# A two-layer decoder on one Trainium2 core: GpSimd's large clearing waits for the second normalised row, and ScalarE calls its table on a constant column at the start

## The chip, the cores and the metric

The kernel runs on one core of one Trainium2 chip. The metric is device microseconds (us) of one execution; a time given for a kernel is the median of several executions. A core has five engines that work beside each other and wait for each other through semaphores: TensorE (PE in the profile; its weight loads are PEld), VectorE (DVE), ScalarE (ACT), GpSimd (POOL) and SyncE (SP), which here issues every DMA.

## The reference, cut to what matters

The input x is 16 sequences of 112 positions with 256 channels. Six blocks follow one another, each adding to x what it makes of a layer-normalised x. The change lies in the first few microseconds of the first block.

```python
def reference(x, ctx_1024, mask, ...):            # x: (16, 112, 256)
    x = x + L0_attn(layernorm(x), Wq, bq, Wk, bk, Wv, bv, Wo, bo)
    x = x + L0_xattn(layernorm(x), ctx_1024, ctx_1024, mask, W_out)
    x = x + L0_ffn(layernorm(x), ...)
    x = x + L1_attn(layernorm(x), ...)
    x = x + L1_xattn(layernorm(x), ctx_1024, ctx_1024, ...)
    x = x + L1_ffn(layernorm(x), ...)
    return x

def L0_attn(x, Wq, bq, Wk, bk, Wv, bv, Wo, bo):   # linear attention, 16 heads of 64
    Q, K = phi(x @ Wq + bq), phi(x @ Wk + bk)     # phi(t) = elu(t) + 1
    V = x @ Wv + bv
    # causal: every position sums over itself and what is ahead of it
    out = num / (den + 1e-6)
    return out @ Wo + bo
```

The function phi(t) is exp(t) for negative t and t + 1 otherwise; the kernel computes it as max(min(exp(z - 1), 1), z) with z = t + 1.

## The kernel before, in words

The program of each engine is written out by hand, in the order in which the engine runs it, and `wait_ge` puts an engine to sleep until a semaphore has a value. No scheduler moves anything. The 16 sequences ("rows" from here on, numbered 0 to 15; row b is a tile of 112 partitions by 256 elements in X) go through the first block in eight pairs p.

The opening, in the order in which the work depends on itself:

- SP issues the DMAs in one list: rows 0 and 1 of x (L379), a part of the constants, the two bias columns, Wq, the rest of the constants, Wk, bv, Wv (the weights by a helper, L371), rows 2 to 15 of x in one transfer (L388), Wo, bo and so on.
- VectorE normalises rows 0 and 1, one after the other: statistics (L246), their aggregation (L1455), then, when GpSimd has made the reciprocal deviation from them (`ln_rstd`, L251 and L253), a subtraction and a multiplication in one instruction (`ln_apply`, L260), which counts the semaphore xn up by one for each row. Then it adds 1 to the bias columns (L1634).
- GpSimd runs its own `phase_a(b)` for b = 0, 1, 2, ...: `ln_rstd` of row b, from b = 2 on the addition of bo to row b - 2 (L1097), and at b = 1 a list of clearings that prepare buffers of the second block: a memset of 128 x 3008 elements of the tile area (L1099), then six small ones in Y_room (L1100 to L1106).
- TensorE transposes both rows (`normed(0)`, L265, four instructions) when xn stands at 2.
- ScalarE copies the four transposes from PSUM into SBUF (its `normed(0)`, L1233). This copy is its first activation; the compiler puts the load of its function table ahead of it.
- TensorE multiplies with Wq and Wk in eight groups of eight recorded matmuls (L272); for each group VectorE adds the bias (L1498), ScalarE makes the exponential (L1222), and VectorE takes the minimum and maximum (L1506). Then come the scores (L583), which VectorE masks (L1489, two at a time), the values (L272 again, with bv added by VectorE in L1512), and the weighted sums (L535, L541). Ahead of the first masking VectorE waits for the DMA of rows 2 to 15, since it normalises row 2 in between.

```python
                if p == 0:
                    dve.wait_ge(ld["x"].sem, 16)
                    dve.wait_ge(ld["a2"].sem, 32)
                    dve.wait_ge(ld["cst"].sem, 16)
                masked(0, 0)
                masked(0, 1)
```

What the clearings prepare is read only by the second block, some 300 us later; the first DMA that waits for them stands behind three rounds of `reciprocals` on SP. Matmuls called `keep_busy` stand at the places between blocks.

Of the kernel before, what the change touches and what calls it, by code (L numbers as in the profile page):

```python
# [29 lines left out]
ACT = mybir.ActivationFunctionType  # L30
# [108 lines left out]
def decoder_kernel(nc, T, out):  # L139
    ctx = ExitStack()  # L140
    with ctx:
        def sb(name, shape, dt=F32):
            return ctx.enter_context(nc.sbuf_tensor(name, shape, dt))

        def sems(prefix, names):
            return {n: Counter(ctx.enter_context(nc.semaphore(f"{prefix}_{n}")), 0) for n in names.split()}
# [19 lines left out]
        minus_one = sb("minus_one", [P, 1])  # L166
# [4 lines left out]
        def xb_(b, lo=0, hi=D):  # L171
            return X[:, bass.ds(b * D + lo, hi - lo)]
# [36 lines left out]
        def take(parts, n, pattern=None, **dims):  # L209
            a = area[0:parts, top[0]:top[0] + n]  # L210
            top[0] += n
            assert top[0] <= AREA
            return a.rearrange(pattern, **dims) if pattern else a
# [8 lines left out]
        A = sems("A", "mv pc xn xb xt xte pg pj ex ph sg sm ds nd chain den rd sc bc nm wd xu")  # L222
# [25 lines left out]
        def ln_rstd(s, b, n_pc):  # L248

            nc.gpsimd.wait_ge(s["mv"].sem, s["mv"].at(b + 1))  # L250
            nc.gpsimd.tensor_tensor(rstd[:, 0:1], mv[:, 1:2], kcol[:, 1, 0:1], ALU.add).then_inc(s["pc"].sem, 1)  # L251
            nc.gpsimd.wait_ge(s["pc"].sem, s["pc"].at(b * n_pc + 1))
            nc.gpsimd.tensor_tensor(rstd[:, 1:2], rstd[:, 0:1], kcol[:, 0, 0:1], ALU.pow).then_inc(s["pc"].sem, 1)  # L253
# [28 lines left out]
        a_z, a_e = take(P, 2 * 4 * S, "p (g n) -> p g n", g=2), take(P, 2 * 4 * S, "p (g n) -> p g n", g=2)  # L282
# [784 lines left out]
        def _(pool):  # L1067
# [23 lines left out]
            def phase_a(b):  # L1091
                if b < B:
                    ln_rstd(A, b, 2)
                if b > 1:
                    pool.wait_ge(A["xn"].sem, A["xn"].at(b - 1))
                    pool.wait_ge(ld["bo"].sem, 16)
                    g_.tensor_tensor(xb_(b - 2), xb_(b - 2), bo0, ALU.add).then_inc(A["xb"].sem, 1)  # L1097
                if b == 1:
                    g_.memset(area[:, B_OWN + 2 * QUAD * SCP:B_OWN + 4 * QUAD * SCP], 1.0).then_inc(pre["bx"].sem, 1)  # L1099
                    g_.memset(b_cv[1][:, :, :, HD:HD + 1], 1.0)  # L1100
                    for t in b_nb:
                        g_.memset(t, 0.0)
                    g_.memset(b_xs[:, :], 0.0).then_inc(pre["bx"].sem, 1)
                    pool.wait_ge(pre["bx"].sem, 2)
                    g_.memset(b_xs.rearrange("s (h c) -> s h c", h=H)[:, :, HD + 1:HD + 2], 16.0).then_inc(pre["bx"].sem, 1)

            for b in range(B + 2):
                phase_a(b)
# [106 lines left out]
        def _(act):  # L1215
            a_ = nc.scalar
# [13 lines left out]
            def normed(p):  # L1230
                act.wait_ge(A["xt"].sem, A["xt"].at(p + 1))
                act.wait_ge(A["pg"].sem, A["pg"].at(12 * (p - 1)))
                a_.activation(a_xnT[p % 2].rearrange("p k (i s) -> p i k s", i=2),  # L1233
                              pb[7][:, 0:4 * S].rearrange("p (i k s) -> p i k s", i=2, k=KT), ACT.Copy).then_inc(A["xte"].sem, 1)

            act.wait_ge(pre["m1"].sem, 3)
            normed(0)
            for p in range(B // 2):
                phase_a(p)
# [764 lines left out]
```

## Time and profile before

| | |
|---|---|
| time, median of 3 executions | 1403.35 us (1402.88 to 1403.44) |
| the profiled execution, its time | 1402.48 us |
| the same execution, span from first to last instruction | 1400.4 us |
| mean granted TensorE clock | 0.987 |
| TensorE matmuls busy | 1333.6 us, 95% |
| VectorE busy | 738.0 us, 53% |
| ScalarE busy | 499.6 us, 36% |
| GpSimd busy | 286.4 us, 20% |

The span and the profiled execution's own time differ by 2.1 us, which lie outside the first and last instruction. Every row of the trace belongs to the profiled execution, so sums are made against 1402.48 us; the median of the three executions is 0.87 us above that. Shares are of the span; an engine that is busy half the time can still be what everything waits for in one place.

### The profile page before, as it was taken

Reading aid. Unit: us, or ns where it says so; the run is one execution under the profiler, and the core shown is the slowest. Engines: PE = TensorE matmul, PEld = TensorE weight load, DVE = VectorE, ACT = ScalarE, POOL = GpSimd, SP = SyncE. Lnnn points to the kernel's source line nnn. Section 1 sums busy time; section 2 is a strip of 40 time slices with the busy share of each in tenths; the row PEclk is TensorE's granted clock in tenths of the full one; section 3 lists DMA queues with packets and bytes.
Section 4 is the critical chain, followed back from the end, with each engine's and each line's share of the span. In section 5 each row is a group of like instructions: output and inputs, shape, how many; then the busy total and the mean of one; then the engine's idle time right before and its main releaser. Section 6 shows DMA issues by size and latency. Waiting matters only on the chain.

```text
span 1400.4 us, 30973 instructions
## 1 busy us (share of the span) xinstructions
PE 1333.6 (95%) x12381; PEld 922.9 (66%) x12381; DVE 738.0 (53%) x1715; ACT 499.6 (36%) x972; POOL 286.4 (20%) x380
## 2 busy tenths in 40 slices
PE   6999999988999999899988999999999899999996
PEld 5777888754666665467664575665757676777764
DVE  5666666654666664477743122020112555678886
ACT  2111111102555555356645223121221444444444
POOL 2000000102211221688724000000001100224431
PEclk9999999997999999999999999999999999999999
DMA  7212211102222220012200200000000000000001
GB/s 208 60 42 54 43 31 31 30 24 52 61 48 66 53 54 7 1 59 67 70 12 1 56 1 1 0 0 0 0 0 1 3 4 3 13 17 16 16 6 54
DMA packets 46995, 44.34 MB, mean 32 GB/s; under 512 B 14512, under 2 KB 43552, under 8 KB 46864
## 3 DMA queue, kind: packets, MB, share of 16 engines
q1 hardware_dynamic: 46864, 42.49, 11.9%
q8 instruction: 95, 1.56, 0.5%
q14 instruction: 36, 0.29, 0.1%
HBM read 38.95 MB, written 2.78 MB: 30 GB/s over the span
## 4 chain that ended last, share of the span: by engine, by line
PE 87%; ACT 4%; issue 3%; DVE 3%; POOL 2%; DMA 0%; ACTq 0%; DVEq 0%; POOLq 0%
PE banks L272 48%; PE banks L736 7%; PE banks L715 4%; PE banks L911 3%; PE banks L853 3%; PE banks L866 3%; PE banks L906 3%; PE banks L265 2%; PE banks L847 2%; PE banks L583 2%; PE banks L752 2%; ACT area L1280 2%; PE banks L541 2%; PE banks L894 2%; ACT area L1357 1%
## 5 line engine op out<-in xcount | busy, mean ns | idle before, releaser
L1620 DVE TENSOR_REDUCE Y_room<-banks 112x2 f32<-112x750 f32 x128 | 115.4, 936 | 85.9 <-PE banks L715 85.9
L1716 DVE TENSOR_REDUCE area<-banks 112x8 f32<-112x896 f32 x96 | 100.2, 1086 | 77.1 <-PE banks L853 77.1
L1280 ACT ACTIVATE area<-banks,Y_room 125x896 f32<-125x896 f32 x96 | 96.7, 1007 | 97.0 <-PE banks L736 87.1
L1357 ACT ACTIVATE area<-banks 112x896 f32<-112x896 f32 x96 | 82.8, 914 | 121.1 <-PE banks L911 121.1
L272 PE MATMUL banks<-room,area 128*112 128x256 f32 (+1 forms) x384 | 120.7, 465 | 3.8 <-issue 3.4
L1856 DVE SCALAR_TENSOR_TENSOR X<-banks,area,X 112x192 f32 (+1 forms) x64 | 26.5, 417 | 160.0 <-PE banks L272 160.0
L736 PE MATMUL banks<-room,area 64*125 64x224 f32 x768 | 100.0, 379 | 6.9 <-ACT area L1280 5.7
L272 PE MATMUL banks<-area,room 128*128 128x224 f32 x512 | 103.5, 362 | 2.0 <-ACT area L1233 2.0
L1413 ACT ACTIVATE room<-banks 128x448 f32<-128x448 f32 x72 | 39.2, 544 | 181.8 <-PE banks L272 181.8
L272 PEld LDWEIGHTS banks<-area,room 128*128 128x128 f32 x512 | 97.8, 194 | 4.6 <-ACT area L1233 2.3
L272 PE MATMUL banks<-room,l 128*128 128x448 f32 x256 | 97.9, 540 | 0.0
L251 POOL TENSOR_TENSOR rstd<-mv,kcol 112x1 f32<-112x1 f32 x32 | 6.1, 192 | 437.4 <-DVE mv L1455 437.4
L272 PEld LDWEIGHTS banks<-room,area 128*112 128x112 f32 x384 | 67.9, 182 | 41.1 <-issue 27.8
L736 PEld LDWEIGHTS banks<-room,area 64*125 64x125 f32 x768 | 65.7, 186 | 33.6 <-ACT area L1280 23.1
L1151 POOL TENSOR_TENSOR area<-area,kcol 112x32 f32<-112x32 f32 x16 | 87.2, 5451 | 1.3
L1222 ACT ACTIVATE area<-area,minus_one 128x448 f32<-128x448 f32 x64 | 42.8, 668 | 115.8 <-DVE area L1498 115.8
L265 PE MATMUL banks<-cst,area 112*128 112x112 f32 x416 | 65.5, 269 | 19.0 <-DVE area L260 10.7
L265 PEld LDWEIGHTS banks<-cst,area 112*128 112x128 f32 x416 | 46.8, 143 | 51.8 <-issue 45.1
L272 PEld LDWEIGHTS banks<-room,l 128*128 128x128 f32 x256 | 48.5, 190 | 47.6 <-issue 47.6
L1181 POOL MEMSET area<- 112x16 f32 x1 | 0.1, 125 | 318.5 <-DVE X L1856 318.5
L272 PEld LDWEIGHTS banks<-dn,room 128*112 128x112 f32 x384 | 62.6, 177 | 3.1 <-issue 3.1
L1498 DVE TENSOR_TENSOR area<-banks,bqk 128x448 f32<-128x448 f32 x64 | 39.9, 623 | 46.9 <-PE banks L272 39.8
(233 smaller groups left out, 2473.7 us busy)
## 6 DMA issues: line engine op xcount, KB each, us to landing
area<-den_scratch SPq DMA_DIRECT2D x32, 224.0 KB, 3.8
Y_room<-in_ctx SPq DMA_DIRECT2D x16, 375.0 KB
area<-in_ctxT SPq DMA_DIRECT2D x64, 93.8 KB
l<-in_l SPq DMA_DIRECT2D x2, 1024.0 KB, 5.2
room<-in_ctxT SPq DMA_DIRECT2D x16, 112.0 KB, 2.2
out<-X SPq DMA_DIRECT2D x16, 112.0 KB, 1.9
X<-in_x SPq DMA_DIRECT2D x1, 1568.0 KB, 21.9
room<-in_Wq SPq DMA_DIRECT2D x1, 1024.0 KB, 6.1
```

The costliest lines, as they stand in the source:

```text
L265: last = nc.tensor.transpose(dst[:, k * parts:(k + 1) * parts], src[:, k * P:(k + 1) * P], ident[0:parts, 0:parts])
L272: last = nc.tensor.matmul(dst, a, w, start=(k == 0), stop=(k == len(lhs) - 1))
L715: last = T3.matmul(pb[r][0:S, 0:SC], b_q[w][o:o + HD + 2, k, r % 2, :], b_ctx[w][o:o + HD + 2, k, 0:SC], start=True, stop=True)
L736: last = T3.matmul(pb[4 + e][0:KC, 2 * i * S:2 * (i + 1) * S], b_ctx[w][o:o + 2 * SLOT, k, c * KC:(c + 1) * KC], b_q[w][o:o + 2 * SLOT, k, ...
L853: last = T3.matmul(pb[2 + j][0:S, c:c + S], c_qd[g % 3][o:o + SLOT, k, e, :], c_kT[g % 3][o:o + SLOT, k, :], start=False, stop=(k == 1 and ...
L866: last = T3.matmul(pb[6][SLOT * a:SLOT * a + HD + 1, t * S:(t + 1) * S], c_v[n % 2][:, 4 * t + a, :], c_pT[:, c:c + S], start=True, stop=True,
L1151: g_.tensor_tensor(c_r[n % 2], c_r[n % 2], kcol[:, 0, :], ALU.pow).then_inc(W["r"].sem, 1)
L1222: a_.activation(a_e[:, g % 2, :], a_z[:, g % 2, :], ACT.Exp, bias=minus_one[:, :]).then_inc(A["ex"].sem, 1)
L1280: a_.activation(b_pT[g][:, c, :, :], banks[0:KC, 4:6, 0:QN], ACT.Exp, bias=b_bias[v][:, c:c + 1]).then_inc(Bs["ex"].sem, 1)
L1357: a_.activation(c_pT[:, i * 8 * S:(i + 1) * 8 * S].rearrange("p (j n) -> p j n", j=2), banks[0:S, 2 + 2 * i:4 + 2 * i, 0:4 * S], ACT.Exp). ...
L1620: v_.tensor_reduce(b_nb[u][:, 4 * a + k:4 * a + k + H + 1:H], banks[0:S, 2 * a:2 * a + 2, 0:SC], AX_X, ALU.max, negate=True).then_inc(Bs[" ...
L1716: v_.tensor_reduce(c_nb[:, 8 * i:8 * i + 8].rearrange("q (j n) -> q j n", j=2), banks[0:S, 2 + 2 * i:4 + 2 * i, 0:4 * S].rearrange("q j (n ...
```

## The change

Two lines are added. On GpSimd, the clearing of 128 x 3008 elements, and with it everything behind it on that engine, waits until VectorE has normalised row 1 (xn at 2). On ScalarE, ahead of the first copy, an exponential is taken of a column of constants (128 x 1, the value -1, bias -1) into the first column of a_e, which the first real exponential overwrites.

```diff
                 if b == 1:
+                    pool.wait_ge(A["xn"].sem, A["xn"].at(2))
                     g_.memset(area[:, B_OWN + 2 * QUAD * SCP:B_OWN + 4 * QUAD * SCP], 1.0).then_inc(pre["bx"].sem, 1)
                     g_.memset(b_cv[1][:, :, :, HD:HD + 1], 1.0)
                     for t in b_nb:
...
             act.wait_ge(pre["m1"].sem, 3)
+            a_.activation(a_e[:, 0, 0:1], minus_one[:, :], ACT.Exp, bias=minus_one[:, :])
             normed(0)
             for p in range(B // 2):
                 phase_a(p)
```

On ScalarE, at the start of its program, the rows were these before (A_xt is the semaphore of the transposes, pre_m1 that of the constant columns):

```order
L1214 UNCONDITIONAL_BRANCH [waits barrier_Pool_Activation_PE_DVE_SP_release]
L1233 ACT_TABLE_LOAD [waits A_pg,A_xt]
L1233 ACTIVATE area<-banks 128x2x2x112 [waits pre_m1]
L1222 ACTIVATE area<-area,minus_one 128x448 [waits A_ph,A_pj] x8
L1233 ACTIVATE area<-banks 128x2x2x112 [waits A_pg,A_xt]
L1222 ACTIVATE area<-area,minus_one 128x448 [waits A_ph,A_pj] x8
```

The table load stood behind the wait for the transposes. And these are the rows of the same place now (line numbers are higher by one, and from the added ScalarE line on by two):

```order
L1215 UNCONDITIONAL_BRANCH [waits barrier_Pool_Activation_PE_DVE_SP_release]
L1238 ACT_TABLE_LOAD
L1238 ACTIVATE area<-minus_one 128x1 [waits pre_m1]
L1234 ACTIVATE area<-banks 128x2x2x112 [waits A_pg,A_xt]
L1223 ACTIVATE area<-area,minus_one 128x448 [waits A_ph,A_pj] x8
L1234 ACTIVATE area<-banks 128x2x2x112 [waits A_pg,A_xt]
```

The table load now waits for nothing, one activation of 128 x 1 is new, and the copy keeps its wait; no second table load stands between them. On GpSimd, around the clearing at b = 1, the rows were these before (A_mv and A_pc belong to the normalisation of rows 0 and 1):

```order
L251 TENSOR_TENSOR rstd<-mv,kcol 112x1 [waits A_mv]
L253 TENSOR_TENSOR rstd<-rstd,kcol 112x1 [waits A_pc]
L251 TENSOR_TENSOR rstd<-mv,kcol 112x1 [waits A_mv]
L253 TENSOR_TENSOR rstd<-rstd,kcol 112x1 [waits A_pc]
L1099 MEMSET area 128x3008
L1100 MEMSET Y_room 125x48
L1102 MEMSET Y_room 112x32 x2
```

And these are the rows of the same place now:

```order
L251 TENSOR_TENSOR rstd<-mv,kcol 112x1 [waits A_mv]
L253 TENSOR_TENSOR rstd<-rstd,kcol 112x1 [waits A_pc]
L251 TENSOR_TENSOR rstd<-mv,kcol 112x1 [waits A_mv]
L253 TENSOR_TENSOR rstd<-rstd,kcol 112x1 [waits A_pc]
L1100 MEMSET area 128x3008 [waits A_xn]
L1101 MEMSET Y_room 125x48
L1103 MEMSET Y_room 112x32 x2
```

The order is the same; the large memset has got a wait for xn, and the small ones stand behind it as before.

## Rows read from the trace of the kernel before

**Rows 1.** The page: busy us, share of the span and instructions of each engine.

```profile
PE 1333.6 (95%) x12381; PEld 922.9 (66%) x12381; DVE 738.0 (53%) x1715; ACT 499.6 (36%) x972; POOL 286.4 (20%) x380
```

**Rows 2.** Chain of waits, first 60 us: start us, us, engine or cause, line.

```profile
7.32 3.33 DVE area L260
...
10.74 0.99 PE banks L265 x4
...
13.09 0.55 ACT area L1233
...
13.69 15.03 PE banks L272 x64
```

**Rows 3.** Timeline of GpSimd, 5.2 to 13.8 us: start, us, engine line operation.

```profile
7.23 2.61 POOL L1099 MEMSET area<- 128x3008 f32 x1
...
10.55 0.17 POOL L1105 MEMSET Y_room<- 112x16 f32 x1
```

**Rows 4.** Timeline of VectorE, the same stretch; in brackets idle time and its releaser.

```profile
5.29 0.41 DVE L260 TENSOR_SCALAR area<-X,mv,rstd 112x256 f32<-112x256 f32 x1 [0.94 <-POOL rstd L253]
...
10.56 0.19 DVE L1634 TENSOR_SCALAR bqk<-bqk 128x16 f32<-128x16 f32 x1
```

**Rows 5.** Line L260, whole run: duration in ns, shortest/median/longest.

```profile
L260 DVE TENSOR_SCALAR area<-X,mv,rstd x16: 400/402/3317, 5.3 to 258.3; 112x256 f32<-112x256 f32 x16
```

**Rows 6.** Timeline of ScalarE, first 60 us.

```profile
11.79 1.28 ACT L1233 ACT_TABLE_LOAD   x1 [11.79 <-PE banks L265]
```

**Rows 7.** Timeline of SP, first 8 us: start and length of the issue.

```profile
2.63 0.43 SPq L371 DMA_DIRECT2D room<-in_Wq  x1
...
5.50 0.89 SPq L388 DMA_DIRECT2D X<-in_x  x1
```

**Rows 8.** DMA issues: count, KB each, us from the issue's start to landing.

```profile
X<-in_x SPq DMA_DIRECT2D x1, 1568.0 KB, 21.9
room<-in_Wq SPq DMA_DIRECT2D x1, 1024.0 KB, 6.1
room<-in_Wk SPq DMA_DIRECT2D x1, 1024.0 KB, 9.7
```

**Rows 9.** Timeline of VectorE, 30 to 36 us.

```profile
30.66 1.15 DVE L1489 TENSOR_TENSOR area<-banks,cst 112x448 f32<-112x448 f32 x2
...
33.34 0.69 DVE L1512 TENSOR_TENSOR area<-banks,room 112x512 f32<-112x512 f32 x1 [0.40 <-PE banks L272]
34.31 1.15 DVE L1489 TENSOR_TENSOR area<-banks,cst 112x448 f32<-112x448 f32 x2 [0.28 <-PE banks L583]
```

**Rows 10.** Timeline of VectorE, 15 to 23 us.

```profile
17.13 0.62 DVE L1498 TENSOR_TENSOR area<-banks,bqk 128x448 f32<-128x448 f32 x1 [6.38 <-issue]
19.68 0.62 DVE L1498 TENSOR_TENSOR area<-banks,bqk 128x448 f32<-128x448 f32 x1 [1.92 <-PE banks L272]
...
21.19 0.62 DVE L1498 TENSOR_TENSOR area<-banks,bqk 128x448 f32<-128x448 f32 x1 [0.36 <-PE banks L272]
```

**Rows 11.** TensorE by line: 18.5 to 19.0, 19.0 to 19.5, 21.0 to 22.6; busy, mean ns.

```profile
L272 PE MATMUL banks<-area,room 128*128 128x224 f32 x3 | 1.3, 574 | 0.0
...
L272 PE MATMUL banks<-area,room 128*128 128x224 f32 x4 | 1.1, 410 | 0.0
...
L272 PE MATMUL banks<-area,room 128*128 128x224 f32 x10 | 2.1, 352 | 0.0
```

**Rows 12.** TensorE in 2 us windows: length, busy (count), granted clock, DMA share, GB/s.

```profile
300.00:302.00 2.00, 0.00 (x0) 1.00 0.00 0
...
304.00:306.00 2.00, 2.00 (x7) 0.54 0.00 0
...
316.00:318.00 2.00, 2.00 (x8) 0.52 0.34 106
...
326.00:328.00 2.00, 2.00 (x10) 0.92 0.01 2
...
336.00:338.00 2.00, 1.53 (x8) 0.64 1.06 129
```

## The prediction

> **What bounds the kernel now.** I read the page first: TensorE is busy for 1333.6 us, 95% of the span, no other engine for more than 738 [rows 1]. A stretch that TensorE spends idle at the start is therefore time on the path that sets the end, unless something later waits for a moment that does not move with it. Then I read the chain of waits of the first 60 us. Between the arrival of the first two rows of x and the first projection it runs through a single VectorE instruction of 3.33 us, four transposes (10.74 to 11.73 us), the copy by ScalarE, which begins only at 13.09, and from 13.69 us on the matmuls [rows 2]. The timelines of the single engines tell why that instruction is so long and what lies between the transposes and the copy.
>
> The long instruction is the normalisation of row 1 (L260). The same instruction for row 0 took 0.41 us [rows 4], and of all 16 the median is 402 ns and the longest 3317 [rows 5]. What is different at 7.32 us is GpSimd: its large clearing began at 7.23 and its list of clearings ended at 10.55 + 0.17 = 10.72 us [rows 3], and VectorE's instruction ended at 7.32 + 3.32 = 10.64 us. It ran as long as GpSimd had something to clear. Between the transposes and the copy lies ScalarE's table load, 1.28 us long, begun at 11.79 us when the transposes were there [rows 6].
>
> **The change part by part.** First, GpSimd's wait. Without a clearing beside it, L260 of row 1 takes the 0.41 us of row 0 and ends at 7.73 instead of 10.64 us: 2.91 us gained, all of it on the chain. What is put off is the clearing and the small ones behind it: 10.72 - 7.23 = 3.49 us of GpSimd, from about 7.8 to about 11.3 us. Only the second block reads what they clear. GpSimd's next step is the normalisation of row 2, which needs rows that land at 27.4 us (below), so its queue has room. One VectorE instruction now lies beside the clearing, the addition to the bias columns (L1634, 0.19 us [rows 4]). Its bounds: it gets ahead of the clearing and costs nothing, or it is held as L260 was, until 11.3 + 0.2 = 11.5 us. Its first reader is the bias addition that began at 17.13 us [rows 10], 12.9 after the shift below, so both ends cost nothing; the cover is 1.4 us.
>
> Second, the table load. It now waits for nothing and lies at the start, while the rows are still on their way; the added activation of 128 x 1 lies there too. ScalarE is idle until 11.79 us, so both are free. Their price without that cover would be 1.28 us for the load, and for the activation less than the 0.55 us of the copy of 128 x 448. What leaves the chain is 13.09 - 11.79 = 1.30 us.
>
> Sum so far: 2.91 + 1.30 = 4.21 us, which puts the first projection at 13.69 - 4.21 = 9.48 us. Wq must be there: issued at 2.63 and landed 6.1 us later, at 8.73 [rows 7, 8], which leaves 0.75 us. Wk takes 9.7 us from an issue between those of Wq and of the later rows, so at the latest 15.2 us; it is needed after four of eight groups, and the second group alone begins its addition at 15.5 after the shift [rows 10]. Neither binds.
>
> **What is late next.** The DMAs of the start do not move with the chain. Rows 2 to 15 of x were issued at 5.50 and landed 21.9 us later, at 27.40 us [rows 7, 8]; VectorE waits for them ahead of the first masking (L1489). That began at 30.66 us [rows 9] and would begin at 30.66 - 4.21 = 26.45 us, 0.95 us ahead of the landing. So VectorE now waits there; with some 0.05 us to get going it is 1.00 us late. It has slack behind that: 0.40 us idle for TensorE's values and 0.28 us idle for its scores [rows 9], 0.68 us together, which it no longer spends. What is left of the lateness is 1.00 - 0.68 = 0.32 us. Bounds: nothing lost, if the rows land a microsecond earlier, or the whole 1.00 us, if the slack does not come back. I take 0.32, which the rows give.
>
> **TensorE's clock** is the term I cannot read directly. In the first group a matmul is recorded with 574 ns, later with 352, and the records between 19.0 and 19.5 us lie between, with 410 [rows 11]: the lower level of 1.2 GHz up to about 19.1 us, 2.4 GHz after it. (The column of the granted clock says 1.00 there; the records decide.) The additions show the same: 2.55 us from the first to the second, then 1.51 [rows 10]. The rise came 5.4 us after the first projection. I assume that it moves with the work. The bounds come from the dips behind 300 us: TensorE stood idle in the window up to 302, and the window from 304 to 306 was low for most of it, which makes a rise after some 4 us; another low stretch ran from 316 to 326 us, some 10 us, with TensorE at work [rows 12]. A rise 1.4 us sooner after the start would gain 0.7 us more for TensorE, which the wait for the rows of x then takes back. A rise 4.6 us later would cost 2.3 us.
>
> **Sum.** 2.91 + 1.30 - 0.32 = 3.89 us. Against the profiled execution that is 1402.48 - 3.89 = 1398.6 us. The median of the three is 0.87 us higher, so the time I predict is 1403.35 - 3.89, rounded to 1399.5 us. Everything behind the first pair of rows is released by semaphores, its DMAs too, and moves with it.
>
> **The rivals.** A measurement of this kernel can tell about 0.2%, 2.8 us, from no change; a time below 1400.5 us is faster, one above 1406.2 slower.
>
> *The clock does not come along.* If the level rises at 19.1 us whenever the matmuls start, the 4.21 us gained are spent at half rate, and 4.21 / 2 = 2.1 us remain: 1401.2 us. For it speaks that the rises in the trace come at no fixed distance from a restart, 4 us once and 10 another time [rows 12]. Against it: TensorE's idle time between the transposes and the first projection shrinks from 13.69 - 11.73 = 1.96 us to 0.7 us, so it works more densely than before, and a later rise is harder to believe than an equal one. The Trainium skill, "TensorE: Matmul & The Clock Gate", Part 1, says that the monitor behind the clock runs freely and is not restarted by a kernel, so the moment of the rise differs between runs. By that rule alone the sum would lie between this rival's 2.1 us and the full gain. The trace holds one such start, so no row here shows the spread. I give it 9%.
>
> *The rows of x bind harder.* The slack of 0.68 us does not come back, or the landing is a little later: 4.21 - 1.00 = 3.2 us, 1400.1 us. For it: the DMA queue is full all through the opening. Against: the two waits of VectorE for TensorE are plain in the rows. 8%.
>
> *The change does not free VectorE.* If L260 of row 1 was held by something else, such as the DMA traffic of the opening, only the table load is gained: 1.3 us, 1402.05 us. Against it: row 0 was normalised at 5.29 us in 0.41, and the long one ended within 0.1 us of the last clearing. 3%.
>
> *Slower: the dips of the clock around 300 us grow together.* Behind 302, 316 and 336 us the level falls [rows 12]. If, 4 us earlier, it stayed down between the dips, from 306 to 316 and from 326 to 336 us, some 20 us would run at half rate and cost 10 us: 1403.35 - 3.9 + 10 = 1409.5 us. It decides once over 2 x (3.9 + 2.8) = 13.4 us more are spent at the lower level. For it: TensorE is not fully fed there, and long low stretches do happen. Against: what goes on there is paced by semaphores and moves as a whole, and three executions agree within 0.56 us. 3%.
>
> **How the numbers follow.** My forecast has the remaining 77%. Faster: the forecast and the rows that bind harder, 0.77 + 0.08 = 0.85. Within 0.2%: the clock that stays and the stall that is not freed, 0.09 + 0.03 = 0.12. Slower: 0.03. The range reaches up to 1401.3 us, which takes in the rival of the clock. Down it goes to 1398.0 us, a gain of 5.3: the full 4.21 us, another 0.7 for a clock that rises sooner, and some 0.4 for the disagreement between executions, all with rows of x that land early enough.
>
> **What would show it.** In the profile of the changed kernel L260 of row 1 takes 0.4 us; GpSimd's large clearing begins at about 7.8 us; a table load stands in the first 3 us and none ahead of the copy; the copy begins at about 8.9 and the first projection at about 9.5 us; the first masking is released by the DMA of x at 27.4 us; weighted sums and all later steps stand 3.9 us earlier than before. I am wrong if the first bias additions are further apart than 2.55 us, if the masking waits past 28 us, or if the steps at 60 us stand 4 us earlier and the end does not.

## The result, and the profile after

| | before | after |
|---|---|---|
| median | 1402.70 us (8 executions) | 1398.01 us (8 executions, 1395.79 to 1400.48) |
| the profiled execution | 1402.48 us | 1398.18 us |
| its span | 1400.4 us | 1396.2 us |

The ratio is 0.9965 with a 95% interval of 0.9955 to 0.9976: 4.9 us faster, between 3.4 and 6.3 (the two medians differ by 4.7). I had predicted 3.9 us and 1399.5 us. The kernel before, timed beside the new one, came out 0.65 us lower than the 1403.35 from which I started; the other 0.8 us of my miss is gain that I had not counted. The measured median lies at the very edge of the range that I gave.

The chain of waits of the changed kernel, first 60 us (start, us, engine or cause, line):

```profile
7.28 0.42 DVE area L260
7.71 0.09 issue
7.80 0.99 PE banks L265 x4
8.79 0.02 issue
8.81 0.55 ACT area L1234
9.37 0.04 issue
9.41 15.18 PE banks L272 x64
24.59 0.97 PE banks L583 x16
```

These rows answer to [rows 2]. The normalisation of row 1 takes 0.42 us where it took 3.33, the copy follows the transposes by 0.02 us where a table load stood between, and the first projection starts at 9.41 instead of 13.69 us, 4.28 us earlier (4.21 predicted). Where the two moved pieces went is in the timeline of all engines, 0 to 60 us:

```profile
0.74 1.28 ACT L1238 ACT_TABLE_LOAD   x1 [0.74 <-PEq L1999]
...
2.04 0.30 ACT L1238 ACTIVATE area<-minus_one 128x1 f32<-128x1 f32 x1
...
7.61 0.17 DVE L1636 TENSOR_SCALAR bqk<-bqk 128x16 f32<-128x16 f32 x1
7.76 2.61 POOL L1100 MEMSET area<- 128x3008 f32 x1 [0.51 <-DVE area L260]
...
11.07 0.12 POOL L1106 MEMSET Y_room<- 112x16 f32 x1
12.86 0.62 DVE L1500 TENSOR_TENSOR area<-banks,bqk 128x448 f32<-128x448 f32 x1 [5.08 <-issue]
...
15.55 0.62 DVE L1500 TENSOR_TENSOR area<-banks,bqk 128x448 f32<-128x448 f32 x1 [2.06 <-PE banks L272]
```

The table load stands at 0.74 us, while nobody needs ScalarE. The large clearing begins at 7.76 us, the addition to the bias columns got ahead of it and took 0.17 us, and the last small clearing ends at 11.19, 1.7 us ahead of the first bias addition. Both covers that I named held.

One thing that I had expected does not appear. The timeline of VectorE, 24 to 31 us, and the DMA of the later rows (its issue began at 5.28 us):

```profile
25.99 0.62 DVE L1508 SCALAR_TENSOR_TENSOR area<-area 128x448 f32<-128x448 f32 x1 [0.20 <-ACT area L1223]
26.53 1.15 DVE L1491 TENSOR_TENSOR area<-banks,cst 112x448 f32<-112x448 f32 x2
...
29.22 0.69 DVE L1514 TENSOR_TENSOR area<-banks,room 112x512 f32<-112x512 f32 x1 [0.40 <-PE banks L272]
30.18 1.16 DVE L1491 TENSOR_TENSOR area<-banks,cst 112x448 f32<-112x448 f32 x2 [0.27 <-PE banks L583]
```

```profile
X<-in_x SPq DMA_DIRECT2D x1, 1568.0 KB, 17.7
```

The masking (L1491) follows the instruction ahead of it without a pause. The rows landed at 5.28 + 17.7 = 22.98 us, not at 27.40 [rows 7, 8], and nobody waited for them. The slack of 0.40 and 0.27 us behind the masking is still there, as in [rows 9].

### The profile page after: what moved, and what is told of

It is laid out like the page before. It is cut to its first block, busy times and chain, and to the rows that moved or that the text cites. A ratio compares the mean times of both kernels' runs of the same rounds, so it can differ in the third digit from the quotient of the medians.

```text
span 1396.2 us, 30974 instructions
## 1 busy us (share of the span) xinstructions
PE 1336.3 (96%) x12381; PEld 924.1 (66%) x12381; DVE 734.8 (53%) x1715; ACT 499.4 (36%) x973; POOL 285.8 (20%) x380
## 3 DMA queue, kind: packets, MB, share of 16 engines
q8 instruction: 95, 1.56, 0.5%
## 4 chain that ended last, share of the span: by engine, by line
PE 88%; ACT 3%; issue 3%; DVE 3%; POOL 2%; DMA 0%; DVEq 0%; ACTq 0%; POOLq 0%
PE banks L272 48%; PE banks L736 7%; PE banks L715 4%; PE banks L911 3%; PE banks L853 3%; PE banks L866 3%; PE banks L906 3%; PE banks L265 2%; PE banks L847 2%; PE banks L583 2%; PE banks L752 2%; PE banks L541 2%; ACT area L1282 2%; PE banks L894 2%; ACT area L1359 1%
## 5 line engine op out<-in xcount | busy, mean ns | idle before, releaser
L715 PE MATMUL banks<-area,room 18*112 18x375 f32 x512 | 64.0, 543 | 0.2 <-DVE Y_room L1622 0.2
## 6 DMA issues: line engine op xcount, KB each, us to landing
X<-in_x SPq DMA_DIRECT2D x1, 1568.0 KB, 17.7
```

What stands on the lines that cost most here:

```text
L715: last = T3.matmul(pb[r][0:S, 0:SC], b_q[w][o:o + HD + 2, k, r % 2, :], b_ctx[w][o:o + HD + 2, k, 0:SC], start=True, stop=True)
```

## Experiments

Eleven runs were made, each beside the kernel before on its chip; two of them repeat the kernel before and the change. This table sets the traces side by side; all points are starts in us, read from the timelines of TensorE. "Scores" is the first L583, "last scores" the last L583 of the first block, "second block" the first product of weights and values there (L752 before).

| kernel | first projection | scores | last scores | second block | span | ratio to before (95%) |
|---|---|---|---|---|---|---|
| before | 13.69 | 28.65 | 297.58 | 341.56 | 1400.4 | |
| e3_before_again | 13.66 | 28.88 | 297.82 | 341.72 | 1400.8 | 0.9998 (0.9989 to 1.0007) |
| e8_before_one_more_instruction | 13.60 | 28.60 | 297.54 | 341.08 | 1400.3 | 0.9999 (0.9990 to 1.0008) |
| the change | 9.41 | 24.52 | 293.46 | 337.26 | 1396.2 | 0.9965 (0.9955 to 0.9976) |
| e11_change_again | 9.44 | 23.29 | 292.23 | 338.62 | 1397.3 | 0.9955 (0.9942 to 0.9968) |
| e1_wait_only | 10.70 | 25.27 | 294.21 | 337.96 | 1397.6 | 0.9980 (0.9971 to 0.9989) |
| e2_exp_only | 12.25 | 26.06 | 295.00 | 338.10 | 1396.6 | 0.9986 (0.9977 to 0.9995) |
| e4_big_clearing_first | 11.65 | 25.80 | 294.74 | 338.02 | 1396.6 | 0.9983 (0.9973 to 0.9993) |
| e6_rows_overlapped | 7.99 | 23.21 | 292.14 | 336.56 | 1397.0 | 0.9962 (0.9948 to 0.9975) |
| e5_tensor_at_work_early | 10.83 | 23.14 | 292.08 | 332.12 | 1391.3 | 0.9933 (0.9920 to 0.9947) |
| e7_both | 10.73 | 23.04 | 291.98 | 331.97 | 1393.0 | 0.9947 (0.9933 to 0.9960) |
| e9_shorter_early_work | 9.19 | 21.49 | 290.43 | 334.30 | 1392.9 | 0.9955 (0.9937 to 0.9973) |
| e10_shorter_early_work_rows | 8.37 | 22.65 | 291.59 | 334.36 | 1393.7 | 0.9952 (0.9937 to 0.9967) |

**One half of the change at a time.** My theory was two separate terms that add; the rival was that one of them carries nearly all of it, or that something else was drawn forward.

```diff
-            a_.activation(a_e[:, 0, 0:1], minus_one[:, :], ACT.Exp, bias=minus_one[:, :])
```

> GpSimd's wait alone, no early exponential. Theory A (two terms that add, each of its own size): row 1 is normalised in 0.41 us, the table load stays between the transposes and the copy, the first projection starts at 13.69 - 2.91 = 10.8 us, and the time is 2.9 us under the kernel before. Theory B (one part carries nearly all of the gain, the other is hidden): 4 us or more under the kernel before, or less than 1.5. The landing of rows 2 to 15 of x: near 23 us if the change itself draws it forward by GpSimd's wait, anywhere between 23 and 28 if it only differs between executions.

```diff
-                    pool.wait_ge(A["xn"].sem, A["xn"].at(2))
```

> The early exponential alone, GpSimd's clearing as before. Theory A: row 1 still takes 3.3 us, the copy follows the transposes without a load, the first projection starts at 13.69 - 1.30 = 12.4 us, and the time is 1.3 us under the kernel before. Theory B: no gain at all, or over 2.5 us. The landing of rows 2 to 15 of x: near 23 us if the early table load draws it forward, anywhere between 23 and 28 if it only differs between executions.

With the wait alone (timeline of all engines, 7 to 12 us) row 1 takes 0.41 us and the load is still in the way:

```profile
7.23 0.41 DVE L260 TENSOR_SCALAR area<-X,mv,rstd 112x256 f32<-112x256 f32 x1 [0.94 <-POOL rstd L253]
...
8.80 1.28 ACT L1234 ACT_TABLE_LOAD   x1 [8.80 <-PE banks L265]
10.10 0.54 ACT L1234 ACTIVATE area<-banks 128x448 f32<-128x448 f32 x1
```

With the exponential alone (7 to 14 us) it is the other way round:

```profile
7.21 3.32 DVE L260 TENSOR_SCALAR area<-X,mv,rstd 112x256 f32<-112x256 f32 x1 [0.94 <-POOL rstd L253]
...
10.63 0.98 PE L265 MATMUL banks<-cst,area 112*128 112x112 f32 x4 [10.63 <-DVE area L260]
11.65 0.54 ACT L1233 ACTIVATE area<-banks 128x448 f32<-128x448 f32 x1 [9.31 <-PE banks L265]
```

At the first projection the halves add: 13.69 - 10.70 = 2.99 and 13.69 - 12.25 = 1.44 make 4.43, against 4.28 together; in both halves the first rows of x had come about 0.1 us sooner, which is the rest. At this place the rival is out. The times alone do not decide it: by the ratios the halves gain 2.8 us (1.5 to 4.1) and 2.0 us (0.7 to 3.2), which is compatible with 4.9 together, but the median with the exponential alone lies 3.2 us under the kernel before, where 1.3 was expected. At the scores, too, the halves gained 3.38 and 2.59 us, 5.97 together, where the whole change gained 4.13. Something between the first projection and the scores does not add. I come back to it with the clock below.

**What held VectorE.** The large clearing runs at once, and only the small ones wait:

```diff
                 if b == 1:
-                    pool.wait_ge(A["xn"].sem, A["xn"].at(2))
                     g_.memset(area[:, B_OWN + 2 * QUAD * SCP:B_OWN + 4 * QUAD * SCP], 1.0).then_inc(pre["bx"].sem, 1)
+                    pool.wait_ge(A["xn"].sem, A["xn"].at(2))
                     g_.memset(b_cv[1][:, :, :, HD:HD + 1], 1.0)
```

> The early exponential stays; GpSimd's large clearing runs at once, and only the small ones behind it wait for row 1. Theory A (VectorE is held as long as GpSimd's clearings follow one another, and finishes with the last of them): row 1 ends at about 9.9 us, 0.75 us sooner than before, and the time is 1.3 + 0.75 = 2.0 us under the kernel before. Theory B (VectorE waits for the one clearing that runs when it begins, and then takes its 0.41 us): row 1 ends at 10.25 us and the time is 1.3 + 0.4 = 1.7 us under. If the large clearing is not what holds it: row 1 takes 0.4 us and the time is that of the change.

Timeline of all engines, 7 to 10.2 us:

```profile
7.18 2.60 POOL L1099 MEMSET area<- 128x3008 f32 x1
7.27 2.66 DVE L260 TENSOR_SCALAR area<-X,mv,rstd 112x256 f32<-112x256 f32 x1 [0.94 <-POOL rstd L253]
9.99 0.18 POOL L1101 MEMSET Y_room<- 125x48 f32 x1 [0.20 <-DVE area L260]
```

VectorE's instruction ended at 9.93 us, 0.15 us after the clearing at 9.78. Theory A had 9.9 and theory B 10.25 us: A holds. Before, the same instruction had not ended between the clearings that follow one another, but with the last of them. The Trainium skill, "SBUF — State Buffer", section "Who interferes with whom", says that when a VectorE instruction in a mode that needs both port pairs (`tensor_scalar` can enter one) meets GpSimd, the engine that issued first holds the shared pair for its whole instruction while the other blocks. The 2.66 us here agree in that VectorE ended only after the clearing; they differ in that 0.15 us were left then, not the 0.41 of the whole instruction. The 3.32 us before show the instruction held over a row of clearings, and not by the first alone.

**The kernel before, again, and with one instruction more.** The one measures the timing, the other asks why the later rows of x came sooner. Both keep the two-part delay of the opening.

```diff
                     rounded_f(q + 2)
                 columns_f(q)
+            a_.activation(minus_one[:, :], minus_one[:, :], ACT.Copy)
```

> The kernel before, unchanged, as a measure of what timing can tell: a ratio of 1.000 with an interval of some 0.1 to 0.15%. If the landing of rows 2 to 15 of x differs between executions, it need not be 27.4 us again; if the change draws it forward, it stays at 27 to 28 us.

> The kernel before with one more activation at the very end of ScalarE's program, of a constant column onto itself. The landing of rows 2 to 15 of x: near 23 us, with the issue taking 0.5 us, if any change of the program draws it forward; 25 to 28 us, with 0.9 us for the issue, if it belongs to the opening of the kernel before. The time: that of the kernel before, within 0.1%.

Unchanged, the kernel gave 0.9998, and the rows landed at 5.49 + 19.9 = 25.4 us. With one more instruction at the end of ScalarE's program they landed at 5.42 + 17.6 = 23.0 us, with VectorE held and the table load late as before. So they come sooner without either half of the change. The landing also differs between two traces of one program (27.4 and 25.4 us before, 23.0 and 24.2 after). The two traces of the untouched program have the two latest landings of all thirteen, and the issue itself took 0.89 us in both, where the others have 0.46 to 0.68; how much of it belongs to the program and how much to the execution, and why, stays open. In no trace of the change or of an experiment did the masking wait for these rows.

**The clock of TensorE.** In the traces so far the second bias addition came between 1.46 and 2.80 us after the first, and the clock rose between 15.2 and 15.5 us for starts at 9.41, 10.70, 11.65 and 12.25 us. I read that as a moment on a grid of its own (theory C). Three kernels were to show it: matmuls on a constant tile, nearly all zeros, ahead of the first transposes (in e5_tensor_at_work_early), the statistics of row 1 taken in tiles of their own while GpSimd works on row 0 (in e6_rows_overlapped), and both.

```diff
                 if p == 0:
+                    pe.wait_ge(pre["av"].sem, 2)
+                    for _ in range(14):
+                        T3.matmul(pb[3][:, 0:P], a_one, a_one, start=True, stop=True)
                     normed(0)
```

> The changed kernel, with 14 matmuls of 128 columns on a cleared tile ahead of the first transposes, whose result nobody reads. Theory C (the clock rises by what TensorE has done, and comes at a moment on a grid of its own, about 15.3 us for any start between 9.4 and 12.3 us; work from 1.6 us on meets an earlier moment): the records of the first projection are 352 ns long from the start, the first additions stand 1.5 us apart, the scores begin near 21.7 us instead of 24.5, and up to 2.9 us are gained over the changed kernel; the masking, at 23.6 us, may then have to wait for rows 2 to 15 of x. Theory D (the moment of the rise does not depend on work ahead of the projections): the rise stays at 15 us and nothing is gained.

```diff
-            for b in range(2):
-                stats_of(A, b, 1, 0)
-                normed(b)
+            stats_of(A, 0, 1, 0)
+            v_.bn_stats(stats_f[:, :], xb_(1)).then_inc(A["chain"].sem, 1)
...
+            v_.bn_aggr(mv_f[:, :], stats_f[:, :]).then_inc(A["mv"].sem, 1)
+            normed(0)
+            dve.wait_ge(A["pc"].sem, A["pc"].at(4))
+            v_.tensor_scalar(a_xn[1], xb_(1), mv_f[:, 0:1], rstd_f[:, 1:2], ALU.subtract, ALU.mult).then_inc(A["xn"].sem, 1)
```

> The changed kernel, with the statistics of row 1 taken in tiles of their own while GpSimd works on row 0. Row 1 is normalised at about 6.5 us instead of 7.7, the first projection begins near 8.2 us, if Wq is there (7.7 to 8.7 us in the traces). Theory A (the rise of the clock moves with the start): 1.2 us gained over the changed kernel. Theory C (the rise stays at about 15.3 us for this start too): half of it, 0.6 us, scores near 23.9 us. If an earlier moment of the grid is met (about 12 us): over 2 us.

> The two edits together. Theory C: scores near 20.5 us, 4 us sooner than in the changed kernel; the masking would begin near 22.5 us and is held until the rows of x have landed (23.0 to 27.4 us in the traces), so 3 to 4 us over the changed kernel if they land at 23, hardly any if at 27. Theory D: 0.6 to 1.2 us over the changed kernel.

With the rows overlapped the first projection began at 7.99 us, as expected, but the additions stood 2.79 us apart. VectorE's timeline, 11 to 16 us:

```profile
11.44 0.62 DVE L1505 TENSOR_TENSOR area<-banks,bqk 128x448 f32<-128x448 f32 x1 [5.08 <-issue]
14.23 0.62 DVE L1505 TENSOR_TENSOR area<-banks,bqk 128x448 f32<-128x448 f32 x1 [2.17 <-PE banks L272]
```

That puts the rise near 13.9 us, 5.9 after the start: not at 15.3. Theory C with its fixed moment falls. In time this kernel is not told apart from the change (0.9962 and 0.9965). With early work the projections ran at the upper level from their start: from 11.5 to 12 us, 0.7 us after it, the matmuls are recorded with 352 ns, where the change still has 581 three and four us after its start. TensorE's timeline, 3 to 13 us:

```profile
3.79 6.03 PE L598 MATMUL banks<-area 112*128 112x128 f32 x28 [3.79 <-DMA cst<-in_consts]
9.65 0.55 PE L265 MATMUL banks<-cst,area 112*128 112x112 f32 x4
10.83 2.35 PE L272 MATMUL banks<-area,room 128*128 128x224 f32 x11 [0.63 <-ACT area L1237]
```

TensorE's program waits for the first constants before anything else, so the early matmuls began at 3.79 us and not at 1.6, and ended at 9.82. They held back the transposes and with them the first projection, to 10.83 us, so the scores missed the expected 21.7 us by 1.4; still they began 1.4 us sooner than in the change. In e7_both the overlapped rows bought nothing for the same reason: it misses its expectation of 20.5 us for the scores by 2.5. So the early work was cut to 9 matmuls, and to 6 with the rows overlapped, and the change was run again on the same chip.

> The changed kernel with 9 early matmuls in place of 14, so that they end at about 7.7 us, just ahead of the transposes. If the rise of the clock comes some 3 to 6 us after TensorE's first work, whatever that work is: first projection at 9.4 us as in the changed kernel, first two additions about 1.5 us apart, scores near 21.8 to 22.3 us, 2.2 to 2.7 us sooner than in the changed kernel. If the long early work itself was needed (it ended only at 9.8 us): the rise near 15 us and scores near 24.5 us as in the changed kernel.

> Rows overlapped, and 6 early matmuls, which end at about 6.4 us. First projection near 8.0 us, rise near 9 us, scores near 20.7 us, 3.8 us sooner than in the changed kernel; the masking would begin near 22.7 us, about when the rows of x land (22.0 to 23.3 us in nine of eleven traces), so up to 0.6 us may be given back. If the pause between the early work and the projections takes the effect away: scores near 23.2 us, as with the rows overlapped alone.

> The changed kernel, unchanged, on the chip of the two others: 0.9965 of the kernel before, within 0.1%. The distance from the first projection to the rise of the clock, 5.75 us in its first trace, may be anything from 3.3 to 6 us, and the scores then begin between 23.3 and 24.6 us.

Nine early matmuls did what was expected, and more: first projection at 9.19, second addition 1.46 us after the first, scores at 21.49 us, 3.0 sooner than in the first trace of the change and 1.8 sooner than in its second. The time does not show it: 1396.27 us against 1396.60 for the change timed beside it, with intervals that overlap nearly whole. Six are not shown to have done anything: scores at 22.65 instead of 20.7 us, additions 1.89 us apart, and the rise came at about 12.4 us, 4.0 after the first projection, a distance that kernels without early work also have (3.2 to 5.9 us). In the three kernels whose early work reached up to the transposes the rise came between about 8.2 and 9.4 us, before the first projection; in the ten others never before 12.4 us. The change itself, run again, is the control that settles the question. Its first projection began at 9.44 us, as in its first trace, and its second addition came 1.46 us after the first instead of 2.69. TensorE by line in the first trace of the change, 14.0 to 14.5, 15.0 to 15.5 and 15.5 to 16.0 us (busy, mean ns):

```profile
L272 PE MATMUL banks<-area,room 128*128 128x224 f32 x3 | 1.3, 581 | 0.0
...
L272 PE MATMUL banks<-area,room 128*128 128x224 f32 x4 | 1.3, 453 | 0.0
L272 PE MATMUL banks<-area,room 128*128 128x224 f32 x5 | 1.1, 353 | 0.0
```

And in the second trace of the same program, 12.0 to 12.5, 12.5 to 13.0 and 13.0 to 13.5 us:

```profile
L272 PE MATMUL banks<-area,room 128*128 128x224 f32 x3 | 1.3, 570 | 0.0
L272 PE MATMUL banks<-area,room 128*128 128x224 f32 x4 | 1.1, 404 | 0.0
L272 PE MATMUL banks<-area,room 128*128 128x224 f32 x4 | 0.9, 352 | 0.0
```

The step from 1.2 to 2.4 GHz came at about 15.2 us in the one and 12.7 us in the other, 5.8 and 3.3 us after the same start. One program has no fixed distance. It is worth half of the 2.5 us: 1.2 us between the scores of the two traces. It also closes the account of the two halves. From the first projection to the scores they took 14.57 us (the wait alone) and 13.81 (the exponential alone), the kernel before 14.96 and the change 15.11: they met an earlier rise, about 4.7 and 3.2 us after the start, and 1.7 of the 1.8 us that did not add are this.

**Where a gain of the opening goes.** From the scores to the last scores of the first block all thirteen traces take 268.93 or 268.94 us. What is gained at the opening arrives there whole. From there to the second block they take between 40.0 us (in e7_both) and 46.4 us (in e11_change_again). That is where most of the remaining difference between the traces comes from; from the second block to the end they differ by another 2.5 us (1058.5 to 1061.0). TensorE's timeline there, in the kernel before (296 to 309 us):

```profile
297.58 1.04 PE L583 MATMUL banks<-area 64*112 64x112 f32 x16
302.05 5.36 PE L272 MATMUL banks<-room,area 128*112 128x256 f32 x16 [3.43 <-issue]
```

In the kernel with 14 early matmuls (292 to 300 us):

```profile
292.08 1.04 PE L583 MATMUL banks<-area 64*112 64x112 f32 x16
294.56 3.68 PE L272 MATMUL banks<-room,area 128*112 128x256 f32 x16 [1.44 <-issue]
```

TensorE idles there for 3.43 us in the one and 1.44 in the other, and the 16 products after it take 5.36 and 3.68 us. After the longer pause the granted clock is down ([rows 12] begin there), after the shorter one it is not. The pause ends when a small table of reciprocals has gone out to memory and come back and VectorE has multiplied with it. VectorE's timeline in the kernel before (288 to 304 us):

```profile
300.80 1.16 DVE L1475 TENSOR_TENSOR area<-banks,area 128x448 f32<-128x448 f32 x2 [2.41 <-DMA area<-den_scratch]
```

SP's timeline in the kernel before, and in the one with early matmuls:

```profile
292.67 0.33 SPq L396 DMA_DIRECT2D den_scratch<-area  x1
296.16 1.23 SPq L402 DMA_DIRECT2D area<-den_scratch  x2
```

```profile
287.16 0.33 SPq L396 DMA_DIRECT2D den_scratch<-area  x1
288.72 1.23 SPq L402 DMA_DIRECT2D area<-den_scratch  x2
```

The way back is issued once the way out has landed: 3.49 us in the one, 1.56 in the other (2.87 and 3.33 in the two traces of the change). In all thirteen traces TensorE's pause differs from this time by 0.33 us at most. The two rounds ahead of this one took 1.55 us in both kernels; why the same 56 KB take 1.5 us once and 3.5 another time is not shown by these runs. The early matmuls end 280 us ahead of this, and two of the four kernels that have them (with 9 and 6) idled 2.20 and 2.23 us there and fell to the lower clock all the same. So what e5_tensor_at_work_early gains beyond its 5.5 us at the scores, some 3.5 us, is not shown to come of the early work. It is no single lucky draw either: its five executions lie within 0.8 us of each other, and e7_both, with the same early work, paused for only 1.39 us. Taken as a whole it is the fastest kernel of the study, 1393.46 us and 0.9933 of the kernel before (0.9920 to 0.9947); that interval lies below the change's first one and overlaps its second, which begins at 0.9942.

## Why the prediction came out as it did

The direction, the two large terms and their places were as predicted. Row 1 was expected to be freed of 2.91 us and the copy of 1.30; 4.28 us were found at the first projection, 0.07 more than their sum, and each half alone gave its own term. That VectorE was held by GpSimd's clearing, and not by the DMA traffic, is shown by the early exponential alone, where the clearing stays and the 3.32 us stay, and by the large clearing run first, where VectorE ends 0.15 us after it.

The step that failed is the term of 0.32 us that I subtracted for rows 2 to 15 of x. I carried their landing, 27.40 us, from the one trace of the kernel before over to the changed program. It did not hold: the changed program has it at 22.98 and 24.20 us, the nine other programs between 22.0 and 23.8, the kernel before itself, traced again, at 25.39, and the masking of the changed kernel at 26.53 us waited for nothing. The rival in which these rows bind harder is out with it, for the traces at hand. The term should have been zero with a small chance of up to one microsecond.

This term is not the whole miss of 0.8 us. In the first pair of traces 4.28 us at the first projection less 0.15 for the clock make 4.13 at the scores, where I had 3.89, and the profiled executions differ by 4.30. The rest, up to the 4.7 us of the medians, is not placed by these runs; it is smaller than what single traces of one program differ by.

The clock was mis-sized rather than misplaced. I let the rise move with the work at a distance of 5.4 us; it came 5.8 us after the start in the first trace of the change, which cost 0.15 us at the scores, and 3.3 us after it in the second, which gained 1.1. My bounds of 4 and 10 us missed the lower end. By my own sign I was wrong here: the first bias additions of the first trace stand 2.69 us apart, further than 2.55. The rival in which the rise stays at 19.1 us is out: no changed kernel has it there. The Trainium skill, "TensorE: Matmul & The Clock Gate", Part 1, which I had cited for that rival, says that the monitor behind the clock runs freely; two traces of one program, 5.8 and 3.3 us, agree with it, and the spread is larger than the half microsecond that the page gives.

My sentence that everything behind the opening moves with it holds up to 297 us and not further. In the first pair of traces the shift was 4.12 us at the last scores, 4.30 at the second block and 4.2 at the end, so it looked rigid; in the second trace of the change it was 5.35, 2.94 and 3.1. The rival of the dips of the clock therefore had its place right and its size wrong: from the last scores to the second block the kernel before takes 43.98 us and the change 43.74 and 46.39, which is a loss of 2.4 us in one trace and not 10. I had held against it that three executions agree within 0.56 us; the eight timed beside the change spread over 3.5. The second trace is the slowest of its five executions, so 2.4 us is not the rule. Over several executions the change keeps about what the opening gives (4.1 us in one trace and 5.4 in the other): the medians differ by 4.7 us in the first set and by 5.9 in the second.

## What to carry to other kernels

Look at each instruction whose longest duration is far from its median, and ask which neighbour runs at just that time: here a clearing that nobody needed for 300 us began 0.09 us ahead of an instruction on the critical chain, and with the small ones behind it cost 2.9 us. The table load cost nothing here once the function was called on a constant while the first data were on their way. And a time of arrival that one trace shows may be one draw: before it becomes a term of a sum, ask whether a second trace would have it, and where it cannot be had, put it into the range and not into the sum.

## What the runs showed that I had not expected

TensorE was given early work, matmuls on a constant tile whose result nobody reads, and in three traces of three ran the real work at the upper level from its start: first additions 1.45 us apart (in e5_tensor_at_work_early) where the kernel before had 2.55. In these the early work began at 3.8 us and went on up to the transposes. It must not delay what follows: 14 matmuls pushed the first projection back by 1.4 us, nine did not. With six the rise came only 8.4 us after the first of them, in one trace; whether six were too few or met a late rise, these runs do not tell.

A pause of TensorE of 1.4 us left the clock up (in two traces); pauses of 2.2 us and more at the same place were followed by a fall to the lower level (5.2 us and up for 16 products instead of 3.7), in all eleven others. How long the pause lasted followed a transfer of 56 KB, which took 1.5 to 3.6 us to land.
